# Pairwise bilinear products of 26 fields: an earlier packed split in tile 0, fourteen tiles of x ahead of the stores, and a third unit on GpSimd

## The edit

- The first packed piece of W is split by ScalarE and VectorE instead of GpSimd. GpSimd begins with the second piece once VectorE has made the three low parts of tile 0's x, and these are now made before VectorE's first multiply.
- `pick` is laid out otherwise (in columns of `W_stack` that are written last), and its zeros take one instruction; the SBUF that it had is freed.
- x has 14 buffers instead of 13: 14 tiles are loaded before the first store.
- From tile 1 on GpSimd multiplies units 1, 5 and 8 (three) instead of 1 and 6 (two). Tile 0 keeps 4 and 8.
- Some orders in tile 0: PE finishes unit 0 before `parts(1)` and turns group 1 a unit earlier; the stores of units 4 and 8 are issued behind those of the VectorE units next to them, and a store of tile 0 waits only for its own engine.

```diff
-UNITS = [((8, 10), VEC), ((7, 11), GPS), ((9,), VEC), ((6, 12), VEC), ((5, 13), VEC), ((4, 14), VEC),
-         ((3, 15), GPS), ((2, 16), VEC), ((1, 17), VEC), ((0, 18), VEC), (tuple(range(19, F - 1)), VEC)]
+UNITS = [((8, 10), VEC), ((7, 11), GPS), ((9,), VEC), ((6, 12), VEC), ((5, 13), VEC), ((4, 14), GPS),
+         ((3, 15), VEC), ((2, 16), VEC), ((1, 17), GPS), ((0, 18), VEC), (tuple(range(19, F - 1)), VEC)]
-    SLOTS, T_BANKS, RING = 3, 2, 13
+    SLOTS, T_BANKS, RING = 3, 2, 14
-    FIRST = [(0, 8, 9), (0, 10, 11), (1, 7, 8), (1, 11, 12), (2, 9, 10), (3, 6, 7), (3, 12, 13), (4, 5, 6), (4, 13, 14),
-             (5, 4, 5), (5, 14, 15), (7, 2, 4), (7, 15, 17), (8, 1, 2), (8, 17, 18), (9, 0, 1), (10, 18, F - 1)]
+    FIRST = [(0, 8, 9), (0, 10, 11), (1, 7, 8), (1, 11, 12), (2, 9, 10), (3, 6, 7), (3, 12, 13), (5, 4, 5), (5, 14, 15),
+             (4, 5, 6), (4, 13, 14), (7, 2, 4), (7, 15, 17), (9, 0, 1), (10, 18, F - 1), (8, 1, 2), (8, 17, 18)]
-        pick = sb("pick", [P, PARTS, 6, D], fp32r)
+        pick = W_stack[:, unit_at[10]:unit_at[10] + (PARTS + 1) * P].rearrange("p (c r) -> p c r", r=P)
 # sync
-                    sp.wait_ge(vec_done, vec_units(t, u))
-                    if gps_units(t, u):
+                    if t > 0 or not by_gps(t, u):
+                        sp.wait_ge(vec_done, vec_units(t, u))
+                    if t > 0 or by_gps(t, u):
                         sp.wait_ge(gps_done, gps_units(t, u))
 # gpsimd
-            pack_high(0)
-            pack_low(0)
+            pool.wait_ge(first_low, NP)
             for j in range(1, PACKS):
                 pack_high(j)
                 pack_low(j)
...
                 multiply(t, 1)
                 x_high(t + 1, 2)
                 x_low(t + 1, 2)
-                multiply(t, 6)
+                multiply(t, 5)
                 x_high(t + 2, 0)
                 x_low(t + 2, 0)
+                multiply(t, 8)
 # scalar
             w_high(1)
+            act.wait_ge(pack_in[0], 16)
+            nc.scalar.activation(pack(HIGH, 0), raw(0), ACT.Copy).then_inc(pack_high_done, 1)
             stack(0, 0)
+            w_high(2)
             stack(0, 1)
             parts(1)
-            w_high(2)
             parts(3)
...
-                copy(t, 6)
+                copy(t, 5)
                 stack(t + 1, 0)
                 stack(t + 1, 1)
+                copy(t, 8)
                 stack(t + 1, 2)
 # vector
-            for q in (0, 4):
-                nc.vector.tensor_copy(pick[:, :, q:q + 2, :], ...).then_inc(pick_zero, 1)
+            nc.vector.tensor_copy(pick[:, :, 0:2 * D], ...to_broadcast([P, PARTS + 1, 2 * D])).then_inc(pick_zero, 1)
...
             w_low(0)
             w_low(1)
+            dve.wait_ge(pack_high_done, 1)
+            nc.vector.tensor_tensor(pack(LOW, 0), raw(0), pack(HIGH, 0).bitcast(fp32), ALU.subtract).then_inc(pack_low_done, 1)
+            x_low(1)
+            x_low(2)
             multiply(0, 0)
             w_low(2)
-            x_low(1)
-            x_low(2)
...
             multiply(0, 7)
+            dve.wait_ge(parts_out, len(SPREAD))
             w_both(3)
 # tensor
-                        q = (2, 0)[part]
+                        at = unit_at[10] + (2 * k + h) % PARTS * P + (2 * D, 0)[part]
...
-                                                pick[:, (2 * k + h) % PARTS, q:q + 4, :].rearrange("p r d -> p (r d)"),
+                                                W_stack[:, at:at + P],
...
-            parts(1)
             finish(0, 0)
+            parts(1)
             parts(3)
             first(1)
             finish(0, 1)
+            turns(1)
             first(2)
             finish(0, 2)
-            turns(1)
             parts(4)
```

More of the change, by code:

```diff
@@ L259, in _ @@
             pool.wait_ge(ident_set, 2)
-            nc.gpsimd.tensor_copy(pick[:, :, 2:4, :], ident[:, :].rearrange("p (c d) -> p c d", c=PARTS).unsqueeze(2)
+            nc.gpsimd.tensor_copy(pick[:, 0:PARTS, 2 * D:].rearrange("p c (r d) -> p c r d", d=D), ident[:, :].rearrange("p (c d) -> p c d", c=PARTS).unsqueeze(2)
                                   .to_broadcast([P, PARTS, 2, D])).then_inc(pick_set, 1)
@@ L414, in _ @@
             dve.wait_ge(warm_set, 1)
-            for q in (0, 4):
-                nc.vector.tensor_copy(pick[:, :, q:q + 2, :], warm[:, 0:2 * P].rearrange("p (c q d) -> p c q d", c=PARTS, q=2)
-                                      ).then_inc(pick_zero, 1)
+            nc.vector.tensor_copy(pick[:, :, 0:2 * D], warm[:, 0:2 * D].unsqueeze(1).to_broadcast([P, PARTS + 1, 2 * D])).then_inc(pick_zero, 1)
             dve.wait_ge(ident_set, 2)
@@ L611, in _ @@
             first(0)
-            pe.wait_ge(pick_zero, 2)
+            pe.wait_ge(pick_zero, 1)
             pe.wait_ge(pick_set, 1)
+            finish(0, 0)
             parts(1)
-            finish(0, 0)
             parts(3)
```

## The program it belongs to

```python
# x: 2048 x 26 x 32, W: 325 x 32 x 32, b: 325 x 32, all float32
_I, _J = np.triu_indices(26, k=1)          # 325 pairs of fields
v_i, v_j = x[:, _I, :], x[:, _J, :]
t = jnp.einsum('bpd,ped->bpe', v_i, W) + b[None, :, :]
return t * v_j                             # 2048 x 325 x 32
```

## Where the time went without the edit

| | before |
|---|---|
| time, median of 3 (us) | 242.55 |
| time of the profiled execution (us) | 242.95 |
| its span (us) | 241.2 |
| PE busy | 198.8 us, 82% |
| DVE busy | 181.3 us, 75% |
| ACT busy | 163.2 us, 68% |
| POOL busy | 141.5 us, 59% |
| moved by DMA | 94.68 MB, mean 393 GB/s |
| one tile of x | 416 KB |

### Its profile

How to read it: one execution, slowest core, us unless ns; L and a number is a source line. 1 busy time by engine, 2 the same in 40 slices (tenths; PEclk the granted TensorE clock), 3 DMA queues, 4 the chain that set the end, 5 groups by cost and what they waited for, 6 DMA issues and landing times.

```text
span 241.2 us, 3591 instructions
## 1 busy us (share of the span) xinstructions
PE 198.8 (82%) x1140; PEld 147.6 (61%) x1162; DVE 181.3 (75%) x358; ACT 163.2 (68%) x267; POOL 141.5 (59%) x173
## 2 busy tenths in 40 slices
PE   8769998999999999999897997979796979793000
PEld 3346776867677777777675775848485757572000
DVE  3988777889798989898887878879696968786000
ACT  7639696969696969696959494958778595930000
POOL 3734857767677676858575676766565656252000
PEclk9999999999999999999999999999999999999555
DMA  7999958999999999999999999999999999999960
GB/s 235 383 410 403 341 220 317 406 412 362 414 420 419 430 436 425 426 431 424 417 432 423 429 413 459 398 437 415 453 404 435 422 439 413 433 416 434 424 274 21
DMA packets 14562, 94.68 MB, mean 393 GB/s; under 512 B 1616, under 2 KB 2640, under 8 KB 10960
## 3 DMA queue, kind: packets, MB, share of 16 engines
q1 hardware_dynamic: 14256, 93.94, 94.4%
q10 hardware_dynamic: 288, 0.52, 0.7%
HBM read 9.26 MB, written 85.20 MB: 392 GB/s over the span
## 4 chain that ended last, share of the span: by engine, by line
DMA 34%; PE 31%; DVE 11%; ACT 9%; issue 6%; DVEq 0%
DMA out_dram<-out_sb 33%; PE slot L548 14%; PE slot L540 12%; DVE out_sb L455 7%; ACT x_stack L361 5%; ACT t_sb L369 3%; PE turned L533 3%; DMA t_sb<-in_L_rec_b_dram 2%; PE slot L578 2%; DVE W_stack L439 1%; DVE x_parts L427 1%; ACT W_stack L348 1%; DVE bias_rows L476 1%; DVE t_sb L474 0%; DVE t_sb L466 0%
## 5 line engine op out<-in xcount | busy, mean ns | idle before, releaser
L455 DVE TENSOR_TENSOR out_sb<-slot,x_sb 128x544 f32<-128x544 f32 (+8 forms) x336 | 166.5, 564 | 35.3 <-PE slot L548 22.8
L548 PE MATMUL slot<-W_stack,x_stack 128*128 128x512 f32 (+15 forms) x560 | 137.6, 360 | 1.2 <-DVE W_stack L439 1.2
L361 ACT ACTIVATE x_stack<-turned 64x512 fp32r<-64x512 f32 (+1 forms) x220 | 119.6, 544 | 14.4 <-PE turned L533 11.3
L540 PE MATMUL slot<-bias_rows,ones 128*128 128x512 bf16 (+1 forms) x314 | 104.8, 382 | 15.6 <-DVE out_sb L455 13.5
L300 POOL TENSOR_TENSOR out_sb<-t_sb,x_sb 128x576 f32<-128x576 f32 (+3 forms) x64 | 80.9, 1285 | 61.4 <-ACT t_sb L369 61.4
L548 PEld LDWEIGHTS slot<-W_stack,x_stack 128*128 128x128 f32 x560 | 95.0, 192 | 14.8 <-issue 1.6
L533 PE MATMUL turned<-ident_r,x_parts 128*128 128x128 f32 (+1 forms) x208 | 72.9, 395 | 2.3 <-DVE x_parts L427 1.5
L540 PEld LDWEIGHTS slot<-bias_rows,ones 128*128 128x128 bf16 x336 | 30.1, 97 | 47.1 <-DVE out_sb L455 19.6
L369 ACT ACTIVATE t_sb<-slot 128x1024 f32<-128x1024 f32 x32 | 32.8, 1026 | 31.7 <-PE slot L548 31.3
L533 PEld LDWEIGHTS turned<-ident_r,x_parts 128*128 128x128 f32 (+1 forms) x208 | 39.7, 196 | 3.5 <-DVE x_parts L427 1.4
L279 POOL TENSOR_TENSOR x_parts<-x_sb,x_parts 128x256 fp32r<-128x256 f32 (+2 forms) x45 | 34.1, 759 | 3.4
(11 more groups left out here) (23 smaller groups left out, 16.1 us busy)
## 6 DMA issues: line engine op xcount, KB each, us to landing
out_dram<-out_sb SPq DMA_DIRECT2D x12, 2816.0 KB, 19.6
out_dram<-out_sb SPq DMA_DIRECT2D x13, 1504.0 KB, 18.9
out_dram<-out_sb SPq DMA_DIRECT2D x13, 880.0 KB, 20.0
x_sb<-in_r_x_dram SPq DMA_DIRECT2D x16, 416.0 KB, 9.1
out_dram<-out_sb SPq DMA_DIRECT2D x3, 1280.0 KB, 8.5
out_dram<-out_sb SPq DMA_DIRECT2D x3, 720.0 KB, 7.3
out_dram<-out_sb SPq DMA_DIRECT2D x3, 576.0 KB, 8.1
out_dram<-out_sb SPq DMA_DIRECT2D x2, 784.0 KB, 8.2
```

The costliest lines, as they stand in the source:

```text
L361: done = nc.scalar.activation(*stack_views(t, h, k), ACT.Copy)
L455: last = nc.vector.tensor_tensor(out_sb[t % 2][:, a:a + w], slot[use_of(t, u) % SLOTS][:, at:at + w], x_sb[t % RING][:, i + 1:F, :].rearra ...
L540: nc.tensor.matmul(slot[use_of(t, u) % SLOTS][:, lo:hi], ones[:, n, :], bias_rows[:, 0:hi - lo], start=True, stop=False)
L548: done = nc.tensor.matmul(slot[use_of(t, u) % SLOTS][:, a:z], x_stack[:, place[i] * P:(place[i] + 1) * P], W_stack[:, unit_at[u] + a:unit_ ...
```

## Measured

The edit saved 1.5% of the run time.

| | before | after |
|---|---|---|
| time, median (us) | 242.84 (241.95 to 243.21, 4 runs) | 238.78 (238.74 to 238.85, 4 runs) |
| ratio | | 0.9845, 95% interval 0.9815 to 0.9875 |
| span of the profiled execution (us) | 241.2 | 236.9 |

By the medians the kernel became 4.06 us faster, 1.7% (the ratio in the table gives 1.6%). From the page of the kernel after: busy time by engine, then DMA's busy share in tenths and GB/s in 40 slices of 5.92 us.

A forecast was written before the change was run, and what follows sets the result against it. DMA was taken as the bound, so bytes' time plus early idle time sets the end. Stores 2 to 3 us sooner plus 1.0 us for x, capped at 3.6, taken as 3.2: 242.55 - 3.2 = 239.35; predicted 239.3 us, range 238.1 to 241.2.

The forecast's parts named there:

- DMA sets the end, and the hole between 32 and 42 us can be filled: DMA engines, full from 110 us on, idle 3.6 us in all between 32 and 42 us; this caps the gain.
- One more tile of x is worth 1.0 us: DMA queue ahead of the stores: 0.43 MB more of x at 426 GB/s fills 1.0 us of the idle time.
- VectorE without GpSimd beside it saves 1.1 us in the subtractions and 1.2 us in the bias split, against 0.7 us for the packed piece: VectorE in tile 0, about 7 to 12 us: two subtractions give 1.1 us, bias split some 1.2, packed piece costs some 0.7.
- Tile 0's stores come 2 to 3 us sooner: First stores of tile 0: expected 2 to 3 us sooner, from VectorE's savings and earlier x splits, turns and stacks.
- The third unit on GpSimd gives nothing: Steady tiles: units computed after about 45 us are off the path, so moving a third to GpSimd gives nothing in itself.
- The strongest way to the other side, a GpSimd that is late with the packs and its units of tile 1: Tile 1: late GpSimd grows the hole some 2 us, x fills 1 us, kernel takes 243.8 us; chance of slower 0.04.

## Review

### Why the prediction was right, and which of its terms were mis-sized

- **The main cause.** The kernel is bound by DMA from about 44 us to its end, and its time is the bytes' time plus the early gaps in which nothing is ready to be stored. The change closed those gaps: over 24 to 44 us the DMA engines' busy share rose from 0.81 to 1.02, 4.2 us of 20, and the time fell by 4.06 us, from 242.84 to 238.78 (by 4.2 us between the two executions that were traced). The gaps closed for two reasons. GpSimd no longer works beside VectorE in the first microseconds, so VectorE's two subtractions take 1.29 us instead of 2.67 and the first store of tile 1 comes at 37.32 us instead of 41.10, and one more tile of x stands in the queue. With the GpSimd wait alone taken out of the changed kernel it took 239.83 us; with the first packed piece given back to GpSimd as well, 242.12 us (240.58 to 242.97); with 13 tiles of x instead of 14, 239.96 us. So GpSimd's place is the larger part (3.3 us at the median, 1.8 us in the fastest execution) and the tile of x the smaller (1.2 us). The new orders and the third unit bought nothing while GpSimd worked beside VectorE: the kernel of 242.12 us has them and the fourteenth tile, and the kernel before with the fourteenth tile alone took 240.96 us (240.79 to 242.07).
- **DMA sets the end, and the hole between 32 and 42 us can be filled.** Right. The prediction capped the gain at 3.6 us of idle time, from three windows. This cap was too small: there was another gap at 24 to 28 us (share 0.85, 0.6 us), and the whole was 4.2 us. The forecast took 3.2 us of the 3.6, and 4.06 came: the mechanism held, the size of the cap and the share taken of it did not. The start is blurred too: the times of the kernel before fall into two groups near 242.0 and 243.1 us, and against these the gain is 3.2 or 4.3 us. The trace in which the idle time was read is of the upper group.
- **One more tile of x is worth 1.0 us.** Right. Taken out of the changed kernel it costs 1.18 us. Put into the kernel before it gives 1.1 us, when executions of the same group are compared (240.8 against 242.0, and 242.0 against 243.1 us), and 1.96 us by the medians of all, in which the two groups are mixed.
- **VectorE without GpSimd beside it saves 1.1 us in the subtractions and 1.2 us in the bias split, against 0.7 us for the packed piece.** Near, but the first was too small: 1.38 us (2.67 to 1.29), 1.25 us (the subtraction of 32 rows 0.98 to 0.69 and the copy 1.38 to 0.42), and 0.69 us. The price of a free subtraction was read from a row with 0.80 us, which GpSimd had disturbed too; free it is 0.65. The charge of 0.7 us for the piece hardly showed. Before, VectorE ended the two subtractions at 12.35 us and waited 0.98 us for TensorE; now it ends them at 9.74 us, and the piece and the two x splits, 1.35 us with the steps between them, lie where it would wait, as TensorE ends unit 0 at 10.90 us and the first multiply starts at 11.09.
- **Tile 0's stores come 2 to 3 us sooner.** Right at the first (14.65 to 12.46, 2.2 us), though by its own terms the prediction had only 1.1 + 1.2 - 0.7 = 1.6 us for it, and the rest without a number. Too small behind it: 3.3 us at the second multiply (17.17 to 13.84) and 3.8 us at the first store of tile 1. Between the first and second multiplies of the kernel before stood two x splits that took 1.76 us beside GpSimd; now they stand earlier and take 0.79 us. The prediction named their new place but put no number on it: this is its mis-sized term.
- **The third unit on GpSimd gives nothing.** Right. With two units again the kernel took 238.49 us (ratio to the kernel before 0.9821, interval 0.9801 to 0.9841), against 238.78 us with three (238.64 to 238.94 in eight executions; not on the same chip, so the 0.3 us between them is not a finding). A tile in the compute's own pace takes 11.9 instead of 11.7 us with three. Both are below the 13.0 us that a tile takes later, where DMA sets the pace (the same wait for a store returned after three tiles, at 148.77 and 187.90 us), so it isn't seen.
- **The strongest way to the other side, a GpSimd that is late with the packs and its units of tile 1.** It didn't come. GpSimd splits its first piece from 11.24 to about 13.2 us, and TensorE reads it first at 14.50 us, only 1.3 us later; unit 1 of tile 1 was multiplied 3.8 us earlier than before (34.70 against 38.50 us).

Open: why the kernel with the first piece given back to GpSimd took up to 243.0 us, while the traced execution, at 240.58 us, is explained to 0.2 us by VectorE's rows (1.96 us there, 1.80 us of time). Handing the first piece to ScalarE and VectorE was not tried alone with the wait kept, and none of the new orders (of the x splits, the turns and the stores) was tried alone, so what each adds once GpSimd is out of the way stays open.

### What to carry to other kernels

When DMA bounds the long part, look for the stretch where its share falls below that of the steady part and add up all such windows, small ones too: the sum is what an earlier start can give, and both sooner stores and more loads queued ahead fill it. A helper engine that starts work early, only because the data has landed, can delay the engine on the critical path; making it wait until that engine's short chain is through was worth 1.05 us here, as its own result was still there in time. Read the price of an instruction from a row where nothing ran beside it, and compare kernels whose times fall into groups group by group.

### What the runs showed of the hardware that wasn't expected

- VectorE and GpSimd, when both read SBUF, block each other in turns rather than both running slower. In the changed kernel without GpSimd's wait, two VectorE subtractions of 64x512 took 2.66 instead of 1.29 us, while GpSimd's subtraction of 128x512 took 1.58 instead of 1.28 us and its copy 0.74 instead of 0.61: VectorE's loss of 1.37 us is about one such GpSimd instruction. Taken singly, VectorE's second subtraction lasted 1.75 us, from 9.25 to 11.00 us, and GpSimd's ran from 8.88 to 10.46 us: VectorE's ended 0.54 us behind it, which is nearly the 0.65 us that it takes free. The Trainium skill, "SBUF — State Buffer", section "SBUF: two separate sides", calls the port pair that the two share an exclusive lock, held for a whole instruction, which a VectorE instruction with two SBUF inputs needs too. These numbers agree with it.
- VectorE's multiplies, which take one input from PSUM, lost nothing: 128x544 took 1.28 us beside GpSimd's copy and subtraction in the changed kernel (11.09 us) and 1.29 us in the kernel before (13.34 us), where GpSimd was idle but for the last 0.3 us.
- The times of the kernel before fall into two groups, near 242.0 and 243.1 us. In a traced execution of the upper group GpSimd's first subtraction began at 7.78 us, and VectorE's copy of 32x512 behind it took 1.38 us; in one of the lower group, of the kernel before with 14 tiles of x, they were 8.36 and 0.72 us, and the first store came 1.1 us sooner. With GpSimd starting behind VectorE's splits eight times lie within 0.3 us (238.64 to 238.94), and with GpSimd's wait left out, where its first subtraction starts at 8.88 us, behind the small copy (0.42 us), four lie within 0.1 us (239.79 to 239.84). That the meeting of copy and subtraction causes the groups is likely but not shown: it rests on one trace of each group, of two different kernels, and on the groups' vanishing.
